# DLRM tower: ids broadcast by DMA and compared from SBUF, row numbers in PSUM, and another order of the first blocks and the last two tiles

### Which function is being tuned?

```python
# 26 tables of V x 128 (V is 1000 or 1250 in 17 of them, 12500 in 8, 125000 in one), batch 2048
e = jnp.stack([tbl_0[ids[:, 0]], ..., tbl_25[ids[:, 25]]], axis=1)
all_emb = jnp.concatenate([bottom_output[:, None, :], e], axis=1)          # 2048 x 27 x 128
gram = jnp.einsum('bfd,bgd->bfg', all_emb, all_emb)
z = gram[:, _TRIU_I, _TRIU_J]                                              # 351 pairs
h = jnp.concatenate([z, bottom_output], axis=1)
h = jnp.maximum(h @ W_top1 + b_top1, 0.0)                                  # 479 -> 512
h = jnp.maximum(h @ W_top2 + b_top2, 0.0)                                  # 512 -> 256
y = h @ W_top3                                                             # 256 -> 1
```

### What does the change do?

The ids of a block no longer come to SBUF once and over the partitions by a product on TensorE: each block's ids, now 16 bits wide, are broadcast by a DMA to 125 partitions, into a ring of three, and the comparison reads them there, while the row numbers it compares with are copied to PSUM once. The banks for picks and turns become four, the ids' two go. The hot tables are loaded in another order, and two blocks that start at tile 2 move into the first window. For tiles 14 and 15 four instead of eight hot tables are gathered; for the other four a block of two tiles is added each. The towers of the last two tiles' windows stand in another order, and the last chunk's input and products have a place of their own.

```diff
-EVEN_A, EVEN_B = [0, 3, 7, 11], [0, 2, 5, 9, 13]
+HOT = [9, 2, 21, 4, 22, 7, 8, 24, 12, 13]
 ODD_A, ODD_B = [2, 4, 8, 12], [2, 6, 10]
-HOT = [9, 2, 21, 4, 22, 7, 8, 24, 12, 13]
-STARTS = [ODD_A, ODD_A, ODD_B, ODD_B, EVEN_A, EVEN_A, EVEN_A, [0, 2, 6, 10], EVEN_B, EVEN_B]
+EVEN_A, EVEN_B = [0, 3, 7, 11, 14], [0, 2, 5, 9, 13]
+STARTS = [ODD_A, ODD_A, ODD_B, ODD_B, EVEN_A, EVEN_A, EVEN_A, [0, 2, 6, 10, 14], EVEN_B, EVEN_B]
...
-EXTRA = {0: 1, 1: 1, 14: 2, 15: 2}
+EXTRA = {0: 1, 1: 1, 14: 1, 15: 1}
...
-LOADED = [5, 6, 8, 4, 7, 9, 0, 1, 2, 3]
-RAW_AT = ["E0", "E1", "E2", "W2", "H1", "GR", "W2", "W1", "H1", "W1"]
+LOADED = [8, 9, 7, 4, 5, 6, 0, 1, 2, 3]
+RAW_AT = ["E0", "E1", "E2", "W2", "GR", "W1", "H1", "HT", "W2", "W1"]
+IDS_RING = 3
+FEATS = 4
...
-LATER = sorted([b for b in blocks() if b[1] > 0], key=lambda b: b[1])
+LATER = sorted([b for b in blocks() if b[1] > 0], key=lambda b: (b[1], LOADED.index(b[0])))
...
+def part(c):
+
+    at = P if c == LAST else 0
+    return (c - 1 if c == LAST else c) % 2, slice(at, at + P * len(CHUNKS[c]))
...
+        hot_idx = sb("hot_idx", [HP, IDS_RING, RING * P], I16)
...
-        featP = psum("featP", [P, 3, 512])
-        idsP = psum("idsP", [P, 2, 512])
+
+        featP = psum("featP", [P, FEATS, 512])
+        rowidP = psum("rowidP", [P, 512])
         workP = psum("workP", [P, 3, 512])
...
             steps = []
-            for c, tiles in enumerate(CHUNKS):
-                if len(tiles) == 2 and t == tiles[-1] + 1:
+            for c, tiles in enumerate(CHUNKS[:LAST - 2]):
+                if t == tiles[-1] + 1:
                     steps += [("hidden1", c, 0)]
-                if len(tiles) == 2 and t == tiles[-1] + 2:
-                    steps += [("hidden1", c, 1), ("hidden2", c, 0), ("y", c, 0)]
-                if len(tiles) == 1 and t == tiles[0] + 1:
-                    steps += [("hidden1", c, 0), ("hidden1", c, 1), ("hidden2", c, 0), ("y", c, 0)]
+                if t == tiles[-1] + 2:
+                    steps += [("hidden1", c, 1)] + ([("hidden2", c, 0), ("y", c, 0)] if c < LAST - 3 else [])
             return steps
 
+        def turns(t):
+            return [("turn", t, g) for g in range(NGROUP + EXTRA.get(t, 0))]
+
+        def picks_from(t):
+            return [("pick", p, 0) for p in range(NPICK) if PICKS[p][1] == t]
+
         def window(t):
 
-            picks = [("pick", p, 0) for p in range(NPICK) if PICKS[p][1] == t + 1]
+            picks = [x for x in picks_from(t + 1) if t != 1 or x not in picks_from(2)[:2]]
+            tower = tower_steps(t)
+            late = [x for x in tower if x[0] == "y"]
+            tower = [x for x in tower if x[0] != "y"]
             steps = []
-            tower = tower_steps(t)
             if t % 2 == 0:
                 steps = picks + tower
             else:
                 while picks or tower:
                     steps += picks[:1] + tower[:1]
                     picks, tower = picks[1:], tower[1:]
-            turns = [("turn", t, g) for g in range(NGROUP + EXTRA.get(t, 0))]
-            if t >= NT - 2:
-                mixed = []
-                while turns:
-                    few = 2 if steps[1:] and steps[1][0] == "y" else 1
-                    mixed += turns[:1] + (steps[:few] if len(turns) > 1 else [])
-                    turns, steps = turns[1:], steps[few:] if len(turns) > 1 else steps
-                return mixed + steps + [("gram", t, 0), ("gram", t, 1)]
-            late = [x for x in steps if x[0] == "y"]
-            steps = [x for x in steps if x[0] != "y"]
-            middle = steps[-1:]
-            steps = steps[:-1]
+            steps, middle = steps[:-1], steps[-1:]
+            rows = turns(t)
             mixed = []
-            while len(turns) > 2:
-                mixed += turns[:1] + steps[:1]
-                turns, steps = turns[1:], steps[1:]
-            return mixed + turns + steps + [("gram", t, 0)] + middle + [("gram", t, 1)] + late
-
-        def prologue():
-
+            while len(rows) > 2:
+                mixed += rows[:1] + steps[:1]
+                rows, steps = rows[1:], steps[1:]
+            return mixed + rows + steps + [("gram", t, 0)] + middle + [("gram", t, 1)] + late
+
+        def first_window():
+
+            picks, rows = picks_from(0), turns(0)
             steps = []
-            turns = [("turn", 0, g) for g in range(NGROUP + EXTRA.get(0, 0))]
-            for p in range(len(FIRST)):
-                steps.append(("pick", p, 0))
-                if p % 2 == 1:
-                    steps += turns[:1]
-                    turns = turns[1:]
-            return steps + turns + [("gram", 0, 0), ("gram", 0, 1)]
-
-        STEPS = prologue() + [x for t in range(1, NT) for x in window(t)] + tower_steps(NT)
+            for k, x in enumerate(picks):
+                steps += [x] + (rows[k // 2:k // 2 + 1] if k % 2 == 1 else [])
+            first, second = picks_from(2)[:2]
+            return steps + rows[len(picks) // 2:] + [("gram", 0, 0), first, ("gram", 0, 1), second]
+
+        def last_windows():
+
+            c = LAST - 3
+            rows = turns(NT - 2)
+            steps = rows[:2] + [("hidden2", c, 0)] + rows[2:] + [("gram", NT - 2, 0), ("y", c, 0), ("gram", NT - 2, 1)]
+            rows = turns(NT - 1)
+            steps += rows[:3] + [("hidden1", c + 1, 0)] + rows[3:]
+            steps += [("gram", NT - 1, 0), ("hidden1", c + 1, 1), ("gram", NT - 1, 1)]
+            steps += [("hidden2", c + 1, 0), ("hidden1", c + 2, 0), ("y", c + 1, 0), ("hidden1", c + 2, 1),
+                      ("hidden2", c + 2, 0), ("y", c + 2, 0)]
+            return steps + [("hidden1", LAST, 0), ("hidden1", LAST, 1), ("hidden2", LAST, 0), ("y", LAST, 0)]
+
+        STEPS = first_window() + [x for t in range(1, NT - 2) for x in window(t)] + last_windows()
+        STAGE_AFTER = {t: max([STEPS.index(("gram", t - 1, 1))] + [STEPS.index(("pick", p, 0)) for p in range(NPICK)
+                                                                   if PICKS[p][1] <= t and t in PICKS[p][2]])
+                       for t in range(1, NT)}
...
-                eng.dma_start(zT[0:K, kt, 0:Q * n], src[:, 0:SHIFTS, :]).then_inc(z_in, 16)
+                eng.dma_start(zT[0:K, kt, part(c)[1]], src[:, 0:SHIFTS, :]).then_inc(z_in[c % 2], 16)
...
-            sp.dma_start(hot_int, hot_ids).then_inc(hot_ids_in, 16)
+
+            def load_ids(p):
+
+                if p >= IDS_RING:
+                    sp.wait_ge(onehot_ready, sum(len(PARTS[a]) for a in range(p - IDS_RING + 1)))
+                cols = len(PICKS[p][2]) * P
+                sp.dma_start(hot_idx[:, p % IDS_RING, 0:cols],
+                             hot_ids[p:p + 1, 0:cols].to_broadcast([HP, cols])).then_inc(hot_ids_in[p % IDS_RING], 16)
...
+            def load_weights():
+
+                sp.wait_ge(lo_ready, NHOT)
+                sp.dma_start(w1_sb[:], w1.rearrange("(c p) n -> p c n", p=P)).then_inc(weights_in, 16)
+                sp.dma_start(w2_sb[:], w2.rearrange("(c p) n -> p c n", p=P)).then_inc(weights_in, 16)
+                for dst, src in ((w3_sb, w3), (b1_sb, b1), (b2_sb, b2)):
+                    sp.dma_start(dst[:], src).then_inc(weights_in, 16)
+
             for k in range(NHOT):
-                if RAW_AT[k] in RAW_AT[:k]:
-                    sp.wait_ge(lo_ready, RAW_AT.index(RAW_AT[k]) + 1)
-                load_table(k)
+                if RAW_AT[k] not in RAW_AT[:k]:
+                    load_table(k)
+                if k < IDS_RING:
+                    load_ids(k)
                 if k == 4:
                     load_bottom(0)
             load_bottom(1)
-            sp.wait_ge(lo_ready, NHOT)
-            sp.dma_start(w1_sb[:], w1.rearrange("(c p) n -> p c n", p=P)).then_inc(weights_in, 16)
-            sp.dma_start(w2_sb[:], w2.rearrange("(c p) n -> p c n", p=P)).then_inc(weights_in, 16)
-            for dst, src in ((w3_sb, w3), (b1_sb, b1), (b2_sb, b2)):
-                sp.dma_start(dst[:], src).then_inc(weights_in, 16)
 
             def regroup(c):
-                shared = c == len(CHUNKS) - 1
+                shared = c == LAST
                 for u in range(2):
                     wait_work_copied(sp, ("gram", CHUNKS[c][-1], u))
                 write_products(sp, c, range(2) if shared else range(Q))
                 if c > 0:
-                    sp.wait_ge(work_full, WORK[("hidden1", c - 1, 1)] + 1)
+                    sp.wait_ge(work_full, WORK[("hidden1", c - 2 if shared else c - 1, 1)] + 1)
                 read_pairs(sp, c, range(2) if shared else range(3))
...
+                elif kind == "pick":
+                    if x + IDS_RING < NPICK:
+                        load_ids(x + IDS_RING)
+                    for k in range(NHOT):
+                        before = [i for i in range(k) if RAW_AT[i] == RAW_AT[k]]
+                        if before and x == FIRST_PICK[before[0]]:
+                            sp.wait_ge(lo_ready, before[0] + 1)
```

(158 more changed lines are left out.)

47 lines of the change are left out of this document (5 added, 42 removed).

### What did one profiled run look like?

One profiled execution on the slowest core, in us unless ns is written; L12 is line 12 of the kernel. 1 busy time (PEld: TensorE's weight loads), 2 busy tenths in 40 slices (PEclk: granted clock), 3 DMA queues, 4 the chain that ended last, 5 costly groups with the idle time before them and its releaser, 6 DMA issues.

```text
span 409.5 us, 12612 instructions
## 1 busy us (share of the span) xinstructions
PE 346.1 (85%) x5732; PEld 296.1 (72%) x5732; DVE 215.4 (53%) x171; ACT 130.9 (32%) x233; POOL 267.5 (65%) x288
## 2 busy tenths in 40 slices
PE   0877879999999999999999899999999924788426
PEld 0876867888888788787888688988887723577325
DVE  5898499896656466794668257753540110011001
ACT  3667431151424251423323341424152310304100
POOL 6777777777777777777777777777777777400000
PEclk9989899999999999999999999999999985989658
DMA  7966345163125312352216221441262253130030
GB/s 200 240 159 137 100 123 159 56 132 94 53 67 128 97 55 66 72 147 58 69 54 145 75 70 54 105 117 55 72 132 91 59 128 95 42 65 0 5 57 1
DMA packets 44996, 37.21 MB, mean 91 GB/s; under 512 B 33467, under 2 KB 38661, under 8 KB 44943
## 3 DMA queue, kind: packets, MB, share of 16 engines
q1 hardware_dynamic: 34308, 17.78, 19.0%
q0 software_dynamic: 8960, 18.37, 16.2%
q10 hardware_dynamic: 1675, 0.26, 0.4%
HBM read 30.19 MB, written 6.20 MB: 89 GB/s over the span
## 4 chain that ended last, share of the span: by engine, by line
PE 74%; DVE 8%; DMA 7%; issue 6%; SPq 2%; ACT 2%; ACTq 0%; DVEq 0%
PE featP L570 15%; PE featP L571 15%; PE workP L600 13%; PE workP L621 12%; PE workP L628 7%; PE featP L583 6%; DVE onehot L415 5%; PE workP L617 4%; DMA scratch<-gram 3%; DMA zT<-scratch 2%; DVE hot_lo L430 2%; PE idsP L543 2%; DMA embT<-table 1%; SPq L260 1%; SPq L269 1%
## 5 line engine op out<-in xcount | busy, mean ns | idle before, releaser
L344 POOL DMA_INDIRECT rows<-table,idx_all x280 | 266.6, 952 | 86.5 <-issue 82.3
L415 DVE TENSOR_TENSOR onehot<-idsP,rowid 125x1536 fp32r<-125x1536 f32 (+4 forms) x105 | 177.7, 1743 | 21.0 <-PE featP L571 19.8
L570 PE MATMUL featP<-onehot,hot_hi 125*128 125x512 f32 (+2 forms) x370 | 136.0, 374 | 12.6 <-DVE hot_lo L430 6.6
L571 PE MATMUL featP<-onehot,hot_lo 125*128 125x512 f32 (+2 forms) x370 | 132.2, 364 | 0.0
L570 PEld LDWEIGHTS featP<-onehot,hot_hi 125*128 125x128 f32 x370 | 71.7, 194 | 23.6 <-DVE hot_lo L430 7.1
L571 PEld LDWEIGHTS featP<-onehot,hot_lo 125*128 125x128 f32 x370 | 71.8, 194 | 7.4
L621 PE MATMUL workP<-zT,w_sb 126*128 126x256 f32 (+1 forms) x216 | 53.5, 389 | 21.8 <-DMA zT<-scratch 21.8
L600 PE MATMUL workP<-embT 128*32 128x27 f32 x4096 | 56.2, 198 | 17.9 <-issue 12.6
L600 PEld LDWEIGHTS workP<-embT 128*32 128x32 f32 x4096 | 47.1, 113 | 31.3 <-issue 29.1
L621 PEld LDWEIGHTS workP<-zT,w_sb 126*128 126x128 f32 x216 | 42.1, 214 | 28.5 <-DMA zT<-scratch 23.2
L350 DVE COPY gram<-workP 128x432 f32<-128x432 f32 x16 | 9.7, 607 | 98.1 <-PE workP L600 93.2
(11 more groups left out here) (31 smaller groups left out, 95.9 us busy)
## 6 DMA issues: line engine op xcount, KB each, us to landing
scratch<-gram SPq DMA_DIRECT2D x28, 189.0 KB
rows<-table,idx_all POOLq DMA_INDIRECT x280
zT<-scratch SPq DMA_DIRECT2D x21, 126.0 KB
embT<-table SPq DMA_DIRECT2D x3, 560.0 KB
w_sb<-table SPq DMA_DIRECT2D x2, 560.0 KB
w_sb<-w SPq DMA_DIRECT2D x1, 1024.0 KB
w_sb<-table SPq DMA_DIRECT2D x2, 448.0 KB
h1T<-table SPq DMA_DIRECT2D x2, 448.0 KB
```

The lines of the kernel that those rows point to most:

```text
L344: nc.gpsimd.indirect_dma_start(rows[:, slot, m, :], None, tables[(COLD + HOT)[GROUP * g + m]], bass.IndirectOffsetOnAxis(ap=idx_all[:, k, ...
L415: nc.vector.tensor_tensor(onehot[:, j % 3, 0:hi - lo, 0:cols], idsP[0:HP, p % 2, 0:cols].unsqueeze(1).to_broadcast([HP, hi - lo, cols]), r ...
L570: nc.tensor.matmul(acc, hot_hi[n][:, c, :], columns, start=c == 0, stop=False)
L571: last = nc.tensor.matmul(acc, hot_lo[n][:, c, :], columns, start=False, stop=c == CUT[n] - 1)
```

### How fast was the old version?

| what | value |
|---|---|
| time, median of 3 runs | 415.02 us (412.59 to 415.11) |
| the profiled execution's own time | 411.35 us |
| its span | 409.5 us |
| PE busy | 346.1 us (85%) |
| POOL busy | 267.5 us (65%) |
| DVE busy | 215.4 us (53%) |
| ACT busy | 130.9 us (32%) |
| mean granted TensorE clock | 0.946 of full speed |
| chain of work that ended last | PE 74%, DVE 8%, DMA 7%, issue 6% |

### Faster or slower?

The kernel now needs 4.8% less time.

The kernel with the change took 394.56 us in the median of 4 runs (393.25 to 396.4), the kernel before 415.06 (4 runs, 412.59 to 416.37): a ratio of 0.9516, 95% interval 0.9455 to 0.9576, so 20.5 us less. The profiled execution took 393.93 us, its span 392.1.

What follows compares the result with a forecast made beforehand. TensorE's fixed step order was taken as the bound, with GpSimd's gathers forbidding much under 382 us. The sum 330.5 + 27.5 + 13 + 12.6 = 383.6 us of span, plus 5, gave 388 us, range 380 to 399.

Steps and rivals of the forecast that it cites:

- the order of the last tiles: TensorE's last tiles: work needing no regrouping fills a 12.5 us gap, three towers' work covers 9.9 us of bare regrouping.
- the start: Before tile 1's gram: the new start may give 2 us.
- the tail: From 330.5 us to gram 15's end 27.5 us instead of 56.6, then 13 of towers and 12.6 of last stretch.
- The towers behind tile 15's gram: Behind gram of tile 15: 13 us of towers' work run over the last regrouping, where 9.9 us were bare.
- The last stretch: Kernel's end, behind the last regrouping: keeps its old length, 409.5 - 396.95 = 12.6 us.
- the danger on SyncE's queue: Id transfers behind regroupings delay VectorE 5 us in seven windows and at the start: 40 us back, about 428 us.
- The spreads: TensorE before the last tiles: 40 spreads of ids leave, 278 to 660 ns each, overlapped: 5 us saved.
- The four added blocks: TensorE before the last tiles: four blocks of 256 columns add 72 products of 282 ns, by overlap an estimated 11 us.
- the hidden2 that leaves: TensorE before 330.5 us: one hidden2 moves out of that stretch into the later gap, 3.65 us.
- The floor of the gathers: GpSimd: 272 gathers 1.257 us apart end near 346 us; what must follow gives a span of about 382 us.

### Why was the prediction right, and where it missed?

The prediction was 388 us (380 to 399); measured were 394.56, inside the range and in the direction forecast. Its main step, the order of the last tiles, was right; one step, the start, pointed the wrong way; others missed by less. The span was forecast as 383.6 us and was 392.1. By the forecast's terms for all that lies before it, tile 13's gram would come 0.4 us later than before, and it came 11.4 later; behind it the tail was 2.9 us shorter than forecast. The range, 11 us wide above the forecast, had room for the miss.

**The main cause of the outcome** is the order of the last two tiles. Before, the first dense layer of tiles 12 and 13 stood among tile 14's turns and waited 12.55 us for the pairs to come back from DRAM, and the last chunk's round trip through DRAM was bare for another 9.2 us. With the old order put back alone into the changed kernel it took 419.94 us instead of 394.56, and waits of 11.87 and 9.84 us stood in the same two places: the order is worth 25.4 us, more than the whole gain. Part of it goes to the broadcast of the ids by DMA: with the ids spread by TensorE again (and with that the row numbers in SBUF and one bank less for picks and turns), and everything else changed, the kernel took 384.75 us, so the broadcast costs 9.8 us.

**The tail.** The step said that from tile 13's gram to tile 15's 27.5 us would remain of 56.6, and 25.6 behind them. Measured from tile 13's copy, 0.9 us ahead of the point from which the forecast counts, were 29.7 and 21.5, together 51.1 against 53.1. The towers behind tile 15's gram cover the round trip, as forecast, in 11.5 us and not 13, 9.9 of them work. The last stretch shrank from 12.6 to 10.0 us, where the sum had kept the old size: TensorE comes to it at full clock, and six products of it take 0.67 us where they took up to 1.65.

**The step that failed: the start.** The prediction gave the start 2 us of gain, without a reason. Up to the end of tile 1's gram (its copy by VectorE) it was 12.0 us slower. The ids of the fourth block were issued behind eight tables, at 13.16 us, and could be compared at 34.56; TensorE stood for 12.06 us and then ran its next block at half clock. With the ids spread by TensorE that copy came at 81.2 us instead of 93.8, in the same load order, so it is the id transfers (row numbers and banks went back with them and were not tried alone, but the wait names the transfer). The cause has two parts. One is the place in the queue: with the ids of six blocks sent ahead of the tables the wait of 12 us was gone and the copy came at 89.1 us. The other is that they are slow: sent ahead, they held the first table back by 7.1 us, 1.9 of it issue. To 128 partitions instead of 125 they held it back by 3.8 us, 2.4 of it issue, and the copy came at 87.1. Of the 5.8 us that remain to 81.2, that later first table can explain up to 3.8; they were not taken apart further. The prediction had looked for the danger on SyncE's queue behind the regroupings, 5 us in each window and at the start. Behind three regroupings those waits are there, 4.3 to 7.6 us, but they fall on VectorE, which was ahead; TensorE felt none of them.

**The spreads.** Forecast were 5 us from 40 products; from tile 1 to tile 12 the kernel was 4.6 us faster than before. Against the kernel with the spreads put back it was 7.5 us, but 3.9 of these lie in one window in which that kernel ran at 0.77 of its clock; up to tile 11 it was 3.6 us. The mechanism holds, and the size about.

**The four added blocks.** Forecast were 11 us for their 72 products; at full clock these start 0.12 us apart, 8.6 us in all. The stretch from tile 12's gram to tile 13's grew by 4.0 us where 11 - 3.65 (for the hidden2 that leaves) = 7.35 were expected. With the blocks undone and eight gathers more in their place the kernel took 392.88 us, within the runs' spread of 394.56, and the stretch 16.3 instead of 17.6 us: TensorE then stood 3.27 us for ScalarE, and ran much of the stretch at a lower clock. Work put where an engine would have waited costs little.

**The floor of the gathers.** Forecast was that 272 gathers end near 346 us; the last started at 347.6. It did not set the time: with eight more gathers, the last at 359.0 us, and without the four blocks the kernel was no slower. That the end can't come much before 382 us was not tested; the fastest profiled execution here, with the ids spread by TensorE, ended at 382.6.

**The comparison's operands.** 16-bit ids from SBUF against row numbers in PSUM took 1748 ns for 125x1536, fp32 ids from PSUM against row numbers in SBUF 1749. Nothing was forecast from it, and nothing came.

**What stays open** are two stands of TensorE around tile 14's gram, 2.10 and 2.64 us, for which the profile names no cause. All four kernels with broadcast ids, this order and the four added blocks have them; the kernel with the ids spread by TensorE has one of 1.04 us, and it was 4.4 us faster from tile 13's gram to tile 15's.

### What carries over to other kernels?

Where one list orders the work, look for the step that waits for a round trip through DRAM and put steps behind its start that need nothing of it; here that was worth 25 us, with the same work. A small transfer that replaces work on a full engine has to be costed at the place where the DMA queues are full, at the start: it waits behind megabytes, or holds them up when put ahead, and a saving of about 5 us later didn't pay for 12 there. Check the partition count of such a transfer as well: with 128 where 125 were needed, six transfers held back what stood behind them by 1.5 us and not 5.2.

### What did the hardware show that was not expected?

- Six broadcasts, 0.48 MB in all, to 125 partitions, in rows of 512 and 768 bytes, delayed the first table behind them by 5.2 us beyond the later issue. 0.48 MB at the 263 GB/s of the kernel without them would be 1.8 us, an estimate. To 128 partitions (0.49 MB) it was 1.5 us.
- A stand of 12.06 us left TensorE at a granted clock of 0.50 (1.2 GHz) from 30 to 38 us, so the wait cost more than its length: the next block's products of 384 columns were 0.32 us apart, and those of the block behind it 0.17 us, at 2.4 GHz.
- Id width and the place of the two operands made no difference to VectorE's comparison (1748 and 1749 ns).
